# Packing and edge products brought to the head of each attention group

### What does this kernel compute?

```python
h = relu(layernorm(x))
# attention, per head: leaky_relu(s_src[i] + s_dst[j]), masked by adj, softmax over j, times h @ W
x = x + attention(h, adj, W, a)
h = relu(layernorm(x))
# two layers of relu(h @ w_self.T + (adj @ h) @ w_neigh.T)
x = x + two_layers(h, adj, w_self_0, w_neigh_0, w_self_1, w_neigh_1)
```

### What was edited?

Group 0 is taken out of the loop on TensorE and ScalarE. In groups 1 to 6 the first tile of packing, all eight units, stands ahead of step 0; in group 0 it is spread over steps 3 to 6. Tiles 1 to 6 spread their units over six steps of every eight, and the last tile over four. In every group the edge products of steps 0 to 3 stand ahead of the first mask product. VectorE's and GpSimd's programs are not touched.

```diff
@@ -65,11 +65,20 @@
 SLOTS_A_BANK = 7
 BANKW = SLOTS_A_BANK * SLOTW
 ACC_BANKS = 7
-PACK_AT = {7 * m + step: (m, (2 * step, 2 * step + 1)) for m in range(PLANES) for step in range(4)}
-KEEP_AT = {7 * m + 7: m for m in range(PLANES)}
+AHEAD = 4
+PACK_AT = {8 * m + step: [(m, u) for u in us] for m in range(1, PLANES - 1)
+           for step, us in enumerate(((0, 1), (2,), (3, 4), (5,), (6,), (7,)))}
+PACK_AT.update({56 + step: [(7, 2 * step), (7, 2 * step + 1)] for step in range(4)})
+PACK_FIRST = {0: [(0, u) for u in range(8)]}
+PACK_LATER = {3 + step: [(0, 2 * step), (0, 2 * step + 1)] for step in range(4)}
+KEEP_AT = {8 * m + 8: m for m in range(1, PLANES - 1)}
+KEEP_AT.update({6: 0, NB - 1: 7})
+KEEP_LATER = {9: 0}
 EP = 11
 EP_AT = {3: 0, 6: 1, 10: 2, 13: 3, 14: 4, 15: 5, 16: 6, 18: 7, 22: 8, 26: 9, 30: 10}
 
@@ -503,33 +512,48 @@
                 pe.matmul(out, lhs, rhs[0], start=first, stop=False, skip_group_check=True)
                 return pe.matmul(out, lhs, rhs[1], start=False, stop=(n == NB - 1), skip_group_check=True)
 
+            def place(g, n, k, h, s, width, fresh):
+                bank = s // SLOTS_A_BANK
+                first = bank in fresh
+                if first:
+                    fresh.remove(bank)
+                    if bank % 2 == 0:
+                        pe.wait_ge(ev_dve, g * 4 + (bank // 2 + 1))
+                    else:
+                        pe.wait_ge(ev_act, g * 3 + (bank // 2 + 1))
+                    pe.sem_inc(waited, 1)
+                mm = product(g, n, k, h, s, width, first)
+                if n == NB - 1 and (s + width) % SLOTS_A_BANK == 0:
+                    mm.then_inc(acc_done, 1)
+                return mm
             def group(g, packs):
+                fresh = set(range(ACC_BANKS))
                 for n in range(NB):
-                    if packs and n in PACK_AT:
-                        m, units = PACK_AT[n]
-                        for o in units:
-                            packing.pack(pe, g * 8 + (8 + m), o)
+                    for m, o in packs.get(n, ()):
+                        packing.pack(pe, g * 8 + (8 + m), o)
+                    if n == 0:
+                        pe.wait_ge(unpacked, g * NB + PLANES)
+                        pe.sem_inc(waited, 1)
+                        for c in range(AHEAD):
+                            for k in range(PLANES):
+                                for h, s, width in pieces(k):
+                                    if h is None:
+                                        place(g, c, k, h, s, width, fresh)
                     pe.wait_ge(masks_ready, g * NB + (n + 1))
                     pe.sem_inc(waited, 1)
                     for k in range(PLANES):
                         for h, s, width in pieces(k):
-                            bank = s // SLOTS_A_BANK
-                            first = n == 0 and s % SLOTS_A_BANK == 0
-                            if first:
-                                if bank % 2 == 0:
-                                    pe.wait_ge(ev_dve, g * 4 + (bank // 2 + 1))
-                                else:
-                                    pe.wait_ge(ev_act, g * 3 + (bank // 2 + 1))
-                                pe.sem_inc(waited, 1)
-                            mm = product(g, n, k, h, s, width, first)
-                            if n == NB - 1 and (s + width) % SLOTS_A_BANK == 0:
-                                mm.then_inc(acc_done, 1)
+                            if n >= AHEAD or h is not None:
+                                mm = place(g, n, k, h, s, width, fresh)
                     mm.then_inc(masks_free, 1)
 
             pe.sem_inc(masks_free, SLOTS)
-            with nc.tensor.Fori(0, OCT - 1) as g:
-                group(g, True)
-            group(OCT - 1, False)
+            group(0, {**PACK_AT, **PACK_LATER})
+            with nc.tensor.Fori(1, OCT - 1) as g:
+                group(g, {**PACK_AT, **PACK_FIRST})
+            group(OCT - 1, {})
 
         @block.scalar
         def _(act):
@@ -550,12 +574,11 @@
                 for n in range(EARLY + 1):
                     compare(g, n)
 
-            def steps(g, packs):
+            def steps(g, keeps):
                 for n in range(EARLY + 1, NB):
                     compare(g, n)
-                    if packs and n in KEEP_AT:
-                        m = KEEP_AT[n]
-                        packing.keep(act, g * 8 + (8 + m), g + 1, 8 * m)
+                    if n in keeps:
+                        packing.keep(act, g * 8 + (8 + keeps[n]), g + 1, 8 * keeps[n])
 
             def copy_acc(g):
                 act.wait_ge(ep, g * EP + 1)
@@ -566,11 +589,14 @@
 
             act.sem_inc(ev_act, 3)
             start(0)
-            with nc.scalar.Fori(0, OCT - 1) as g:
-                steps(g, True)
+            steps(0, {n: m for n, m in [*KEEP_AT.items(), *KEEP_LATER.items()] if n != 6})
+            start(1)
+            copy_acc(0)
+            with nc.scalar.Fori(1, OCT - 1) as g:
+                steps(g, KEEP_AT)
                 start(g + 1)
                 copy_acc(g)
-            steps(OCT - 1, False)
+            steps(OCT - 1, {})
             copy_acc(OCT - 1)
 
         @block.vector
```

### What does the profiler show before the change?

How to read it: one execution, slowest core, us unless ns; L and a number is a source line. 1 busy time by engine, 2 the same in 40 slices (tenths; PEclk the granted TensorE clock), 3 DMA queues, 4 the chain that set the end, 5 groups by cost and what they waited for, 6 DMA issues and landing times. The chain is left out here.

```text
span 2860.0 us, 117686 instructions
## 1 busy us (share of the span) xinstructions
PE 2666.2 (93%) x50825; PEld 2131.9 (75%) x50825; DVE 2020.1 (71%) x6603; ACT 1473.0 (52%) x1510; POOL 191.8 (7%) x266
## 2 busy tenths in 40 slices
PE   4589999989989999999999999979999999999999
PEld 4589999989989989989989999934444444444444
DVE  5777787788777788777777789777555556555554
ACT  3478877877877878877877888722000000000000
POOL 1111011111111101101101000000000000000000
PEclk9789999999999999999999999989999999999999
DMA  7765455455455445445545310020000000000000
GB/s 111 88 75 50 45 63 63 38 70 64 38 69 60 44 63 65 45 63 63 47 63 62 33 33 18 4 86 1 1 1 0 0 0 1 26 5 30 0 29 15
DMA packets 59501, 116.71 MB, mean 41 GB/s; under 512 B 6816, under 2 KB 16032, under 8 KB 59040
## 3 DMA queue, kind: packets, MB, share of 16 engines
q0 software_dynamic: 36864, 67.13, 27.2%
q1 hardware_dynamic: 22176, 42.54, 4.3%
HBM read 302.45 MB, written 8.52 MB: 109 GB/s over the span
## 5 line engine op out<-in xcount | busy, mean ns | idle before, releaser
L503 PE MATMUL acc<-X,MK 128*128 128x66 f16 x16384 | 1499.8, 194 | 31.3 <-issue 31.1
L544 ACT ACTIVATE MK<-SN,TB 128x1024 fp8e5<-128x1024 f32 x1232 | 1327.8, 1139 | 350.0 <-PE acc L504 311.3
L504 PE MATMUL acc<-X,MK 128*128 128x66 f16 x16384 | 1497.9, 193 | 2.8 <-issue 2.7
L503 PEld LDWEIGHTS acc<-X,MK 128*128 128x128 fp8e5 x16384 | 1250.3, 97 | 35.6 <-issue 35.6
L504 PEld LDWEIGHTS acc<-X,MK 128*128 128x128 fp8e5 x16384 | 1142.9, 98 | 3.9 <-issue 3.8
L503 PE MATMUL acc<-X,AU 128*128 128x132 f16 (+1 forms) x4608 | 932.2, 217 | 10.7 <-DVE MK L611 6.4
L504 PE MATMUL acc<-X,AU 128*128 128x132 f16 (+1 forms) x4608 | 931.1, 216 | 7.5 <-issue 7.3
L811 PE MATMUL sum<-ED,HS 128*128 128x512 fp8e5 x4096 | 891.6, 379 | 1.5 <-ACT HS L939 0.7
L611 DVE TENSOR_TENSOR MK<-MK,AU 128x2048 uint16<-128x2048 uint16 x512 | 626.5, 1224 | 294.5 <-ACT MK L544 286.8
L811 PEld LDWEIGHTS sum<-ED,HS 128*128 128x128 f16 x4096 | 400.9, 98 | 481.0 <-issue 6.4
L954 DVE TENSOR_SCALAR ED<-PK 128x128 uint16 (+1 forms) x4096 | 463.0, 189 | 373.2 <-PE sum L811 373.1
(11 more groups left out here) (113 smaller groups left out, 672.4 us busy)
## 6 DMA issues: line engine op xcount, KB each, us to landing
CA<-in_adj POOLq DMA_DIRECT2D x256, 256.0 KB, 5.8
SN<-srow SPq DMA_DIRECT2D x32, 512.0 KB, 5.4
PK<-in_x SPq DMA_DIRECT2D x8, 512.0 KB, 11.6
XG<-in_x SPq DMA_DIRECT2D x8, 512.0 KB, 9.2
x<-XG SPq DMA_DIRECT2D x8, 512.0 KB, 6.6
H1T<-x SPq DMA_DIRECT2D x8, 512.0 KB, 6.5
XL<-x SPq DMA_DIRECT2D x16, 256.0 KB, 3.1
out<-XL SPq DMA_DIRECT2D x16, 256.0 KB, 3.1
```

What stands on the lines that cost most here:

```text
L503: pe.matmul(out, lhs, rhs[0], start=first, stop=False, skip_group_check=True)
L504: return pe.matmul(out, lhs, rhs[1], start=False, stop=(n == NB - 1), skip_group_check=True)
L544: c = act.activation(MK[:, n % SLOTS, h, :], SN[:, h, :], ACT.Relu, bias=TB[:, n, h:h + 1], scale=BIG, saturate=False)
```

### How long did it take before?

| what | us |
|---|---|
| median of three runs | 2867.73 (2867.06 to 2874.82) |
| time of the profiled execution | 2861.78 |
| span of its trace | 2860.0 |
| TensorE products, busy | 2666.2 (93%) |
| VectorE, busy | 2020.1 (71%) |
| ScalarE, busy | 1473.0 (52%) |

### What happened to the run time?

The edit cost 1.1% of the run time.

The changed kernel took 2899.54 us (median of four runs, 2897.88 to 2900.77) against 2867.61 us: a ratio of 1.0114, with a 95% interval of 1.0090 to 1.0137. The profiled execution took 2899.69 us, with a span of 2897.9 us; the two profiled executions differ by 37.9 us. Ratios and their intervals here are estimated from all runs and can differ by 0.1% from the quotient of two medians.

A forecast was written before the change was run, and what follows sets the result against it. TensorE was taken to set the pace in the attention groups. Gains of 2 us at five boundaries, 4 at group 0's end and 3 from edges sum to 9, counted as 7 for strip loads: 2860 us, range 2846 to 2872.

The forecast's parts named there:

- TensorE sets the pace: In the attention groups TensorE is busy almost throughout and loses time only where one group ends and the next opens.
- the gap at a group's opening is the jump back: TensorE's 4.15 us standstill before a group's first packing is the loop's jump back, whose code has to be fetched.
- work at the head can't fill the gap: Work put at the head of a group comes after the loop's jump back, so it can't fill that pause.
- four strips loading at once may hold up code: Four strips now load at once and may hold up code, so 7 us of the 9 us gain are counted.
- half clock would fall on cheaper work: At five boundaries half clock falls on packings, 16 costing 0.70 us against 0.51; some 0.4 us each, 2 us in all.
- both ends of group 0 would bring 7 us: Group 0's end, without jump and with packing in the bank wait: about 4 us; edges during the first mask wait: 3 us.
- The strongest way to slower: Packing doesn't bring the clock back, edges run at half clock: about 3 us more at six boundaries, 2878 us; slower 0.12.
- edges at half clock: Part of the strongest way to slower: edges at the groups' openings run at half clock too.

### Why was the prediction wrong?

**The main cause.** TensorE's code comes in packets of 16 KB, each a block of 256 instructions by count. The change moved the start of the loop from 145 to about 9 instructions ahead of a packet's end. At that place the loads of adjacency strips held up code for longer: away from the openings of groups 1 to 6, TensorE's pauses went from 27.6 to 56.5 us. With 16 empty counts (instructions that only raise a semaphore) ahead of the loop, and all the work ordered as in the change, these pauses were 34.9 us and the kernel took 2852.45 us, 0.9958 of the kernel before, where the change as made took 1.0114 of it. For the changed kernel the place of the loop in its packets is worth 1.5%, more than the whole loss of 1.1%. What it costs depends on the strip loads around it: with the change's place kept and only the four strip loads after the first tile spaced out, the kernel took 1.0064. And moving the loop of the kernel before to 9 instructions ahead of a packet's end, with no work changed, made it slower too: 1.0066, of which 0.2% is the 136 counts themselves. With 152 counts, its loop 7 instructions behind a packet's border, it took 1.0006. So the place alone is worth some 0.6%, and the rest of the 1.5% comes of the place together with the changed order of the work.

**That TensorE sets the pace, and that the gap at a group's opening is the jump back: right.** In groups 1 to 6 of both kernels nearly every pause of over 0.5 us ends 1.2 to 2.1 us after a 16 KB packet of code has landed, and the last group, which no strip loads disturb, has no such pause inside it.

**That work at the head can't fill the gap: right, but half the story.** The prediction took the fetch after a jump as one fixed wait, 4.15 us in the group that it read. It is one wait for the block that holds the loop's start, and a second where that start lies near the block's end. In the changed kernel three packings ran between a pause of 3.6 to 3.9 us and one of 2.3 to 3.0 us, at each of five jumps. The second pauses come to 13.0 us. They took the place of a pause that the kernel before had in the last step of each group, 12.5 us before groups 1 to 6, where a block began 81 instructions ahead of the first packing; no block begins there any more. So the pauses at the head came out even at 36.1 us, and against the kernel before the second pause is not what made the loss.

**That four strips loading at once may hold up code: the mechanism right, the size wrong.** This is the step that failed. The prediction took 2 us off the gain for it. In groups 1 to 6 the pauses between 5 and 30 us behind the opening rose from 2.2 to 17.5 us, and those in the last third of a group from 3.8 to 20.0 us: 31.5 us together, while those between fell by 2.6. In the profiled executions these groups took 36.1 us longer, and the time of the kernel rose by 31.9. The term could not be sized without the loop's place, which the prediction left out: with 16 counts ahead of the loop the same four loads in a row left 3.8 us of early pauses. Nor does it take four loads in a row: each of the changed kernel's 21 pauses in the last third ended behind a packet that began to move 4.3 to 5.1 us after a single strip load was issued.

**That half clock would fall on cheaper work, 0.4 us a group: not seen.** The time at 1.2 GHz in groups 1 to 6 went from 61.4 to 64.9 us, and the part of it in which products ran from 39.6 to 52.4 us. After each opening TensorE now stopped once or twice more, and in three of the six groups it fell back to 1.2 GHz for another 3.4 us. With the 16 counts the time at 1.2 GHz was 37.5 us, so part of the gain at the better place is clock. (Ordinary products didn't quite double: from one start to the next they took 61 to 64 ns at half clock and 35 to 37 at full.)

**That both ends of group 0 would bring 7 us: about 2 us.** The prediction counted 4 us for group 0's end, where no jump stands any more, and 3 us for edges that run while TensorE waits for the first mask. The first product of group 1 starts at 369.37 us with 64 packings done; in the kernel before the first packing of group 1 starts at 369.09 us. The lead is these 64 packings, 2.0 us, less 0.3 us. At the end of group 0 TensorE still stood 1.87 us ahead of the packings, until 1.57 us after a packet of code, and 1.24 us for a bank behind them. The edges did run while TensorE waited for the first mask, but that wait ended at 155.33 us instead of 153.42.

**The strongest way to slower was another one.** The prediction named edges at half clock. With no edges ahead the kernel took 2903.55 us, no less than with them, so the edges' place is not the cause. Half clock on running products did cost more, but about 6 us in six groups, by an estimate from the 39.6 and 52.4 us above, where that way had 18.

**What stays open.** With the loop 9 instructions ahead of a packet's end, the changed kernel still costs more than the kernel before does there (1.0114 against 1.0066); the late pauses (20.0 against 8.6 us) differ, and each follows a single strip load, but which of the packing's later steps brings the load to the wrong moment was not tried. Each kernel was run at two or three places out of 256, so what a typical place costs isn't known. Runs of the kernel before at that place differ by 25 us among themselves, so a finer split isn't to be had from these numbers.

### What carries over to other kernels?

Where an unrolled loop is many packets of code long (some 45 here), count the instructions ahead of it, and see how near to a packet's end the loop begins: a change that adds code ahead of a loop moves every fetch in it. Before judging a reordering by some tenths of a per cent, try it with a few empty instructions ahead of the loop; here 16 of them turned 1.1% slower into 0.4% faster. Keep loads, one as well as four in a row, away from the moment at which the engine enters a new block of code and needs the next packet.

### What did the runs show of the hardware that was not expected?

- A packet of code moves in 0.9 to 1.4 us in nine cases of ten, but with four strip loads in flight (256 KB each, 8.4 us to land in the median) it began to move 5.6 and 3.9 us after TensorE had entered the block: TensorE was 218 and 242 instructions into its 256, where it is 3 to 71, with a median of 16, in the last group, which loads no strips. The DMA view of the kernel after from 590 to 606 us shows how full the engines were then; only two instruction packets (0.03 MB) went through:

```profile
q0 software_dynamic: 576, 1.05, 68.7%
q8 instruction: 2, 0.03, 0.7%
...
CA<-in_adj POOLq DMA_DIRECT2D x4, 256.0 KB, 8.4
```

- A pause of 2 to 3 us behind a first pause cost twice here, in time and in clock. From 586 to 598 us the granted clock of the kernel after was 0.59, and 0.83 in the 11 us behind; in the kernel with 16 counts the same stretches had 0.74 and 0.97:

```profile
586.00:598.00 12.00, 7.72 (x120) 7.53 (x120) 10.43 (x13) 7.08 (x9) 2.51 (x4) 0.59 0.45 44
598.00:609.00 11.00, 8.77 (x217) 8.44 (x216) 6.48 (x9) 4.38 (x4) 0.00 (x0) 0.83 0.53 55
```

```profile
582.00:594.00 12.00, 8.34 (x155) 8.24 (x153) 9.30 (x13) 9.46 (x11) 2.11 (x4) 0.74 0.48 61
594.00:605.00 11.00, 11.00 (x332) 11.00 (x330) 9.09 (x13) 7.25 (x7) 0.00 (x0) 0.97 0.59 62
```

The columns after the length are the busy time of TensorE's products, its weight loads, VectorE, ScalarE and GpSimd, with instructions in brackets, then the granted clock, the DMA share and GB/s.

- 136 and 152 empty counts on TensorE delayed its first product by 6.0 and 7.5 us, although it waited for a mask there anyway: the counts ran 0.15 us apart, 21 and 23 us in all, and outlasted that wait.
